# The loop over the steady groups of a two-layer kernel, written out

## The diff under test

The loop over groups 2 to 30 is unrolled while the program is built. Every engine gets the same steps in the same order with the same waits, 29 times over; the group is an integer, so the values to wait for and the addresses in DRAM are constants. Groups 0, 1 and 31 are as before.

```diff
@@ -367,8 +367,8 @@ def groups(eng, name, do):
                     do(step, 0, False)
             both(0, None, False)
             both(1, 0, False)
-            with eng.Fori(0, NG - 3) as i:
-                both((i, 2), (i, 1), False)
+            for a in range(2, NG - 1):
+                both(a, a - 1, False)
             both(NG - 1, NG - 2, True)
             for step in order:
                 if step[0] == "B":
```

## The program it belongs to

```python
def gnn(x, adj, Wq, Wk, Wv, bv, Wo, bo):          # stage A, on layernorm(x)
    q, k = x @ Wq.T, x @ Wk.T                     # 12 heads of 32
    v = x @ Wv.T + bv
    scores = q k^T * 384 ** -0.5 + 2 * adj        # rows of zeros are left out
    return (softmax(scores) v) @ Wo.T + bo

def ffn(x, Wqk, bqk, Wv, bv, conv_w, conv_b, Wg1, bg1, Wg2, bg2, Wp, bp):  # stage B
    gate = softmax(relu(x @ Wg1 + bg1) @ Wg2 + bg2)   # the best two of three
    q, k = x @ Wqk + bqk                          # 3 experts of 128
    q[0] = conv(q[0])                             # three taps along the tokens
    ys[e] = softmax(causal(q[e] k[e]^T * 128 ** -0.5)) (x @ Wv[e] + bv[e])
    return concat(ys * gate) @ Wp + bp

x = x + gnn(layernorm(x), adj, ...)
x = x + ffn(layernorm(x), ...)
```

## The kernel as it stood

| what | before |
| --- | --- |
| time, median of 3 runs | 2481.59 us (2480.32 to 2482.2) |
| profiled execution, first to last instruction | 2475.8 us |
| TensorE matmul busy | 2257.3 us, 91% |
| TensorE weight load busy | 1600.7 us, 65% |
| VectorE busy | 1989.4 us, 80% |
| ScalarE busy | 1634.7 us, 66% |
| GpSimd busy | 1331.7 us, 54% |
| mean granted TensorE clock | 0.991 |
| chain that ended last | PE 69%, DVE 19%, issue 9% |
| instruction queues (q14 and q8) | 176 packets, 1.58 MB |

### One profiled run, no edit

One profiled execution on the slowest core, in us unless ns is written; L12 is line 12 of the kernel. 1 busy time (PEld: TensorE's weight loads), 2 busy tenths in 40 slices (PEclk: granted clock), 3 DMA queues, 4 the chain that ended last, 5 costly groups with the idle time before them and its releaser, 6 DMA issues.

```text
span 2475.8 us, 60030 instructions
## 1 busy us (share of the span) xinstructions
PE 2257.3 (91%) x16896; PEld 1600.7 (65%) x16896; DVE 1989.4 (80%) x7876; ACT 1634.7 (66%) x5290; POOL 1331.7 (54%) x1193
## 2 busy tenths in 40 slices
PE   2799999999999999999999999999999999999988
PEld 1566666666666666666656666666667666666566
DVE  4788777788777888777888777887877887778884
ACT  2677666676676676666776666766666766667763
POOL 1555565555564644655645655545646556546443
PEclk9899999999999999999999999999999999999999
DMA  5221122211222211222111222112222112221110
GB/s 146 56 59 44 49 68 68 68 43 36 59 68 68 55 48 34 68 68 68 47 46 45 68 68 68 43 39 56 68 68 57 49 34 65 68 68 49 48 28 26
DMA packets 142176, 141.49 MB, mean 57 GB/s; under 512 B 16816, under 2 KB 141360, under 8 KB 142000
## 3 DMA queue, kind: packets, MB, share of 16 engines
q1 hardware_dynamic: 142000, 139.91, 20.9%
HBM read 39.18 MB, written 25.17 MB: 26 GB/s over the span
## 4 chain that ended last, share of the span: by engine, by line
PE 69%; DVE 19%; issue 9%; ACT 1%; SPq 1%; DVEq 0%; DMA 0%; POOL 0%; POOLq 0%; ACTq 0%
PE A_bank L470 25%; PE B_bank L470 22%; PE A_bank L530 6%; DVE S L838 5%; PE B_bank L549 4%; DVE smax L846 3%; PE A_bank L542 3%; DVE V L829 3%; PE B_bank L524 3%; PE A_bank L517 2%; PE B_bank L534 2%; PE B_bank L496 2%; DVE g_tmp L788 1%; DVE g_tmp L782 1%; PE A_bank L496 1%
## 5 line engine op out<-in xcount | busy, mean ns | idle before, releaser
L625 ACT ACTIVATE S<-S,sbias,s_unit_neg 128x128 f32<-128x128 f32 x1536 | 736.6, 485 | 274.2 <-DVE smax L846 274.2
L977 POOL TENSOR_TENSOR S<-S,rowf 128x512 f32<-128x512 f32 x384 | 389.0, 1041 | 612.7 <-DVE rowf L865 612.7
L838 DVE CUSTOM_DVE_ANT_0 S<-A_bank,adj 128x128 f32<-128x128 f32 x1536 | 354.3, 284 | 98.8 <-issue 43.6
L982 POOL TENSOR_TENSOR S<-S,row2f 128x384 f32<-128x384 f32 x128 | 105.8, 827 | 354.7 <-DVE row2f L873 354.7
L625 ACT ACTIVATION_READ_ACCUMULATOR S<-S,sbias,s_unit_neg 128x1 f32 x1536 | 295.2, 192 | 0.0
L640 ACT ACTIVATE PT<-A_bank 128x512 f32<-128x512 f32 x384 | 217.2, 592 | 75.9 <-PE A_bank L530 75.9
L846 DVE TENSOR_REDUCE smax<-S 128x4 f32<-128x512 f32 x384 | 260.1, 677 | 0.0
L994 POOL TENSOR_SCALAR h<-x,mv,rstd 128x384 f32<-128x384 f32 x128 | 212.6, 1661 | 27.5 <-POOL rstd L990 27.5
L530 PE MATMUL A_bank<-ident,S 128*128 128x128 f32 x1536 | 216.8, 275 | 7.7 <-DVE V L829 4.5
L944 POOL TENSOR_SCALAR h<-xin,mv,rstd 128x384 f32<-128x384 f32 x126 | 212.8, 1699 | 13.9 <-issue 7.1
L530 PEld LDWEIGHTS A_bank<-ident,S 128*128 128x128 f32 x1536 | 182.2, 142 | 28.0 <-DVE V L829 4.7
(11 more groups left out here) (168 smaller groups left out, 6609.1 us busy)
## 6 DMA issues: line engine op xcount, KB each, us to landing
xin<-in_x SPq DMA_DIRECT2D x32, 768.0 KB, 4.7
Qs<-q_hi SPq DMA_DIRECT2D x256, 96.0 KB, 2.2
Ks<-k_hi SPq DMA_DIRECT2D x256, 96.0 KB, 2.2
out<-x1res SPq DMA_DIRECT2D x128, 192.0 KB, 1.9
Qs<-q_lo SPq DMA_DIRECT2D x128, 96.0 KB, 2.2
Ks<-k_lo SPq DMA_DIRECT2D x128, 96.0 KB, 2.2
adj<-in_adj SPq DMA_DIRECT2D x32, 256.0 KB, 3.2
S<-in_wq SPq DMA_DIRECT2D x1, 576.0 KB, 5.8
```

Source lines behind the costliest of these rows:

```text
L625: ins = nc.scalar.activation(S[b % 2][:, h, :], S[b % 2][:, h, :], ACT.Exp, bias=sbias[b % 2][:, h:h + 1], scale=s_unit_neg[:], accum_out= ...
L838: ins = nc.vector.tensor_tensor_reduce(S[b % 2][:, h, :], src[:, j * T:(j + 1) * T], adj2[:, b, :], 1.0, 3.0e38, ALU.add, ALU.min, smin[b ...
L977: nc.gpsimd.tensor_tensor(S[b % 2][:, hs, :], S[b % 2][:, hs, :], rowf[b % 2][:, hs].unsqueeze(2).broadcast_to([P, HPC, T]), ALU.mult).the ...
```

## On the chip

New time over old: 0.9699, so faster.

| what | before | after |
| --- | --- | --- |
| time, median of 4 runs | 2480.95 us (2477.4 to 2482.2) | 2405.21 us (2404.71 to 2407.3) |
| ratio, 95% interval | | 0.9699 (0.9687 to 0.9711) |
| profiled execution, first to last instruction | 2475.8 us | 2403.7 us |
| instructions in the trace | 60030 | 52336 |
| PE busy, DVE busy | 2257.3, 1989.4 us | 2250.9, 1958.9 us |

The kernel became 3.0% faster, 75.7 us by the medians. The first three lines are POOL's first operation in groups 2, 3 and 4, which answer to the earlier trace rows; the next two are VectorE's timeline at the start of group 3, where the jump back used to be, as in the earlier trace rows (start us, us, then the instruction).

The account below looks back on a forecast made before the run. TensorE, busy 91% of the span and handing over to VectorE at score evacuation, was taken as the busiest engine. Removing 28 jumps back at 2.55 us gives 71 us: 2481.6 - 71 = 2410 us, range 2400 to 2432.

Parts of the forecast that it names:

- The price of a jump: Loop over groups: group 3, reached by a jump back, takes 75.1 us against group 2's 72.5 us; difference 2.6 us.
- The lower bound of a jump: TensorE at a later group boundary: waits of 1.5 and 0.6 us for banks, some 2.1 us per jump.
- Constants in place of registers: Waits in the loop: should bring little by themselves, since group 2 uses registers and still takes 72.5 us.
- the other side: Written-out groups: new code stalls VectorE twice in each of 29 groups, giving about 2560 us; slower 0.04.

## Looking back

### Why the prediction was right

The main cause: at each of the 28 jumps back to the head of the loop, VectorE stood still for 2.8 us until the instructions at the target had been brought in, and TensorE, which needs VectorE to free PSUM banks there, lost some 2.6 us of it. With the loop, all 28 jumps and all register waits kept, and only one instruction added to VectorE's body that announces the jump ahead of time, the kernel took 2407.8 us against 2479.9 us: 72.1 us, where the change gained 75.7 us, without writing anything out.

- The prediction was 2410 us (2400 to 2432), the measurement 2405.2 us (0.9699, 0.9687 to 0.9711). It forecast 71 us off, 28 jumps at 2.55 us. The announced jump gave 72.1 us, 2.57 us a jump, so the size of this term held.
- The price of a jump was read off the kernel before, whose first pass of the loop is entered without a jump: 72.5 us against 75.1 us for a later pass. That reading held. In a kernel in which VectorE's body held 14 groups, with one jump back, the group with the jump took 75.1 us and the others 72.3 to 73.4 us.
- It is VectorE's jump alone. With VectorE alone written out the kernel took 2398.9 us; with the other four engines written out and VectorE in its loop, 2490.3 us. TensorE, which was busy for 91% of the span, jumped as often and showed 0.16 us of idle time there, and the same 0.16 us at that step once it was written out.
- That the wait is for instructions is seen twice in the traces. In the kernel before, exactly one instruction packet of 8 KB is read inside each of VectorE's 28 idle times. With the jump announced, the packet and all but 0.2 to 0.3 us of the idle time are gone, though the branch is still taken. What fills the 1.7 us between the packet's end and VectorE's first operation is not known from the traces.
- The Trainium skill, "Runtime: NRT & Kernel Launch", section "Instruction fetch mechanics", says that a taken branch whose target is not in the small window of loaded instructions has to wait for its code. The trace agrees, with 2.8 us of idle time at each jump and one packet of code read inside it.
- The lower bound of a jump, 2.1 us from the waits of TensorE's matmuls at one boundary, was too low: the period says 2.6 us. In the same window of the kernel before (1088 to 1097.2 us) TensorE's weight loads wait longer than its matmuls for the same two operations of VectorE, 2.7 us together, which is nearer to the period.

```profile
PEld A_bank L470 <- DVE smax L846: 1.7, 1, 1.7
PEld A_bank L470 <- DVE V L829: 1.0, 1, 1.0
```

- Constants in place of registers were said to bring little, because a group with register waits and no jump took 72.5 us, and the sum put them at nothing. It was little, but not nothing: at most some 0.2 us a group. From GpSimd's first operation of group 2 to that of group 31 the profiled execution took 2100.2 us with the announced jump and 2094.8 us with VectorE alone written out. That is 5.4 us, no more than the idle time of 0.2 to 0.3 us left at each announced jump. With one jump back in 28 groups, where the other boundaries have no such idle time, none of the 27 other groups took less than 72.3 us, while about half of the groups with all five engines written out took 72.2 us. The whole times put the difference higher, 9 us (2398.9 against 2407.8 us), but the stretch ahead of group 2, whose steps are the same in all these kernels, took anything from 189 to 194 us in their profiled executions, so a few microseconds of a whole time say little here. On VectorE itself the mean of the small operation that writes `sbias` fell from 407 to 350 ns, and the idle time ahead of the one that writes `mv` from 18.9 us in all to 1.0 us.
- A step missed on the other side. The fear was that new code for every group would stall VectorE. It did not: with all engines written out its score operations show 0.3 us of "issue" in the whole execution. But TensorE's code, to which the sum gave no term, did cost something. All five engines written out took 2405.2 us, VectorE alone 2398.9 us, so about 6 us were given back; with the other four written out and VectorE in the loop the loss is clear of noise, 1.0042 (1.0028 to 1.0056). With TensorE kept in its loop and the other four written out the ratio was 0.9676 with even groups, level with VectorE alone written out (0.9673); with SyncE kept in its loop it was 0.9697 with uneven groups, level with all five written out (0.9699).
- So the total was partly luck. Over the same stretch, group 2 to group 31, the profiled executions give 74.4 us for the announced jump (2174.6 to 2100.2 us), 5.4 us more for writing VectorE out (to 2094.8 us) and 7.8 us back for writing out the other four (to 2102.6 us). The last two were not in the forecast and nearly cancel.

### What to carry to other kernels

Where a kernel has a loop, look for the pass that is entered without a jump and compare its period with the next one; the difference times the jumps is about what announcing the jump can bring, and writing out that engine adds little to it, some 5 us here. Then ask which engine's jump it is: here only VectorE's counted, and writing out that engine alone (2398.9 us) beat writing out all five (2405.2 us). An idle time at a loop's head that is put down to "issue", or to a matmul that ended long before, is the mark of it, the more so with an instruction packet inside it.

### What the runs showed of the hardware that was not expected

The instruction packets of the runs add up. On q14 there are 19 in the kernel with the announced jump; VectorE's jumps add 140; VectorE written out adds 61 (80 in all); the engines other than VectorE and TensorE, written out, add 54 (134 with VectorE written out, 213 = 19 + 54 + 140 with VectorE in its loop). TensorE written out raises q8 from 17 to 137 packets of 16 KB. So the loop of VectorE read 140 packets where 29 written-out groups read 61: keeping the loop did not save instruction reads. The register work makes the body longer, but that is not all: with 14 groups in a pass, register waits and one jump, VectorE adds 85 (158 in all). Why the announced jump reads none at all is not known from these traces.

The reading of TensorE's code holds up SyncE's issues, and the data with them. In the written-out kernel, 32 of SyncE's issues between 200 and 2280 us took 1.0 to 2.7 us in place of 0.6 us, and during every one of the 32 a q8 packet was being read. With TensorE kept in its loop and the other four written out a single issue was that long; with SyncE kept in its loop instead there were 33, so it is not SyncE's own code. At the longest, between 1044 and 1048 us, transfers drop from over 300 GB/s to nearly none for some 1.8 us (the second line gives 40 equal slices of the window). SyncE's four issues there took 4.63 us, where four of them usually take 2.5 us, and that group took 73.5 us in place of 72.2 us.

```profile
DMA  9921925426999999994100000000000000000049
GB/s 174 205 72 31 246 67 97 87 77 179 297 323 323 333 338 348 338 318 144 31 0 0 0 0 0 0 0 5 5 10 10 10 10 10 10 20 20 20 128 261
...
q8 instruction: 1, 0.02, 3.6%
```

```profile
1043.13 0.59 SPq L446 DMA_DIRECT2D adj<-in_adj  x1
1043.82 4.63 SPq L441 DMA_DIRECT2D Ks<-k_hi  x4
```

By what way the packet holds up the issue, and whether the transfers stop for the packet or for want of issues, the traces do not show.
